# Local attention with a feed-forward part: the output projection ahead of the products with v, and the residual addition ahead of the normalization

## The edit

On TensorE all eight matmuls of `project_o` now come in one run, directly after the second half of the output's transposition and before the first products with v of the next tile; before, they were split in three runs between the products. On VectorE `add_attention` now stands before `normalize_o`. The amount of work and the waits stay the same.

```diff
@@ -1064,6 +1064,12 @@
                     turn_o(*lagged(i, t, 4), 1, live(i, t, 3))
 
 
+                if live(i, t, 4):
+                    if live(i, t, 2):
+                        wait(pe, v_ev, 2 * (g - 2) + 1)
+                    else:
+                        wait(pe, resid, g - 4)
+                    project_o(*lagged(i, t, 4), range(PAIRS))
                 if live(i, t, 3):
 
                     if ffn and t >= 1:
@@ -1071,16 +1077,6 @@
                     else:
                         wait(pe, onorm, 2 * (g - 4) + 2)
                     product(*lagged(i, t, 3), (0, 1, 2, 3))
-                if live(i, t, 4):
-                    if live(i, t, 2):
-                        wait(pe, v_ev, 2 * (g - 2) + 1)
-                    else:
-                        wait(pe, resid, g - 4)
-                    project_o(*lagged(i, t, 4), (0, 1))
-                if live(i, t, 3):
-                    product(*lagged(i, t, 3), (4, 5))
-                if live(i, t, 4):
-                    project_o(*lagged(i, t, 4), (2, 3))
                 if live(i, t, -1):
 
                     if live(i, t, 2):
@@ -1089,9 +1085,7 @@
                         wait(pe, rot, 4 * g + 4)
                     turn_x(*lagged(i, t, -1))
                 if live(i, t, 3):
-                    product(*lagged(i, t, 3), (6, 7))
-                if live(i, t, 4):
-                    project_o(*lagged(i, t, 4), (4, 5, 6, 7))
+                    product(*lagged(i, t, 3), (4, 5, 6, 7))
                 if ffn and t == 3:
 
                     if live(i, t, -1):
@@ -1365,10 +1359,10 @@
                     sum_squares(i, t, 1)
                 if live(i) or live(i - 2) and t == 0:
                     inverse_norms(i, t)
+                if live(i, t, 4):
+                    add_attention(*lagged(i, t, 4))
                 if live(i, t, 3):
                     normalize_o(*lagged(i, t, 3))
-                if live(i, t, 4):
-                    add_attention(*lagged(i, t, 4))
                 if live(i - 2) and t == 3:
                     add_ffn(i - 2)
```

## What the kernel has to compute

```python
DIM, DEPTH, HEADS, DIM_HEAD, WINDOW = 128, 6, 16, 64, 32

def attn_layer(x, Wqkv, qs, ksc, Wo):
    q, k, v = jnp.split(x @ Wqkv, 3, -1)            # then split into 16 heads
    q = l2norm(q) * qs
    k = l2norm(k) * ksc
    q = q * cos * scale + rotate_half(q) * sin * scale
    k = k * cos * inv + rotate_half(k) * sin * inv
    out = local_attention(q, k, v)                  # windows of 32, each also sees the window before
    return out.transpose(0, 2, 1, 3).reshape(b, n, INNER) @ Wo

def local_attention(q, k, v):
...
    attn = jax.nn.softmax(jnp.where(mask, -max, sim), -1)
    out = jnp.einsum('bhwij,bhwje->bhwie', attn, bv2)

def ffn_layer(x, g, bln, W1, b1, W2, b2):
    a, gate = jnp.split(layernorm(x) @ W1 + b1, 2, -1)
    return a * gelu(gate) @ W2 + b2
```

## Baseline

| | us |
|---|---|
| median of 3 executions | 2601.99 |
| lowest, highest | 2594.39, 2608.48 |
| profiled execution, its own time | 2584.38 |
| its span in the trace | 2582.6 |
| TensorE matmuls busy | 2211.5 (86%) |
| VectorE busy | 1954.5 (76%) |
| ScalarE busy | 1424.9 (55%) |
| GpSimd busy | 918.7 (36%) |

### One profiled run, no edit

One profiled execution on the slowest core, in us unless ns is written; L12 is line 12 of the kernel. 1 busy time (PEld: TensorE's weight loads), 2 busy tenths in 40 slices (PEclk: granted clock), 3 DMA queues, 4 the chain that ended last, 5 costly groups with the idle time before them and its releaser, 6 DMA issues. The chain is left out here.

```text
span 2582.6 us, 89519 instructions
## 1 busy us (share of the span) xinstructions
PE 2211.5 (86%) x33762; PEld 1444.3 (56%) x33762; DVE 1954.5 (76%) x4991; ACT 1424.9 (55%) x2938; POOL 918.7 (36%) x910
## 2 busy tenths in 40 slices
PE   3999899679988898889888988888888888898985
PEld 2555555436555555556555655555555555555663
DVE  7668788778877787778777877777777877787872
ACT  1546456245655565556555655566555655565664
POOL 0000000055444444444444444454444444444430
PEclk9999999789999999999999999999999999999997
DMA  3100000012322213222132222322122322212221
GB/s 102 62 1 1 1 1 1 0 32 63 91 64 53 54 49 99 62 54 55 50 96 62 59 55 52 89 65 61 50 56 56 93 64 53 54 49 64 57 66 38
DMA packets 119533, 137.68 MB, mean 53 GB/s; under 512 B 53844, under 2 KB 66520, under 8 KB 118376
## 3 DMA queue, kind: packets, MB, share of 16 engines
q1 hardware_dynamic: 119144, 131.97, 19.2%
HBM read 24.26 MB, written 1.09 MB: 10 GB/s over the span
## 5 line engine op out<-in xcount | busy, mean ns | idle before, releaser
L1391 POOL TENSOR_TENSOR b_qk<-b_rotA,b_rotB 128x512 f32<-128x512 f32 x384 | 487.1, 1271 | 517.2 <-DVE b_rotB L1243 515.9
L1399 POOL TENSOR_TENSOR b_qk<-b_qk,b_rn 128x512 f32<-128x512 f32 x384 | 388.2, 1042 | 556.3 <-DVE b_rn L194 556.3
L1238 DVE TENSOR_TENSOR b_rotA<-bank,tab 128x512 f32<-128x512 f32 x384 | 264.7, 689 | 378.7 <-ACT b_sq L1121 375.6
L888 PE MATMUL bank<-W,b_xT 128*128 (+1 forms) x768 | 451.9, 672 | 99.6 <-DVE y L1325 86.8
L1121 ACT ACTIVATE b_sq<-bank 128x512 f32<-128x512 f32 x384 | 229.7, 598 | 531.2 <-PE bank L888 530.8
L903 PEld LDWEIGHTS bank<-ident,b_qk 128*128 128x128 f32 x1536 | 206.7, 150 | 218.4 <-issue 196.8
L1243 DVE TENSOR_TENSOR b_rotB<-bank,tab 128x512 f32<-128x512 f32 x384 | 261.1, 680 | 0.0
L903 PE MATMUL bank<-ident,b_qk 128*128 128x128 f32 x1536 | 248.6, 288 | 11.5 <-POOL b_qk L1399 11.2
L992 PE MATMUL bank<-W,b_oT 128*128 (+1 forms) x1536 | 245.0, 292 | 7.1 <-ACT b_oT L1156 1.0
L963 PE MATMUL bank<-b_kT,b_qT 64*32 64x64 f32 x12288 | 188.7, 246 | 61.7 <-issue 61.5
L1251 DVE TENSOR_REDUCE b_ssq<-b_sq 128x16 f32<-128x1024 f32 x192 | 224.2, 1209 | 0.0
(11 more groups left out here) (155 smaller groups left out, 3761.4 us busy)
## 6 DMA issues: line engine op xcount, KB each, us to landing
b_vp<-b_v SPq DMA_DIRECT2D x576, 128.0 KB
b_vp<-b_v SPq DMA_DIRECT2D x336, 64.0 KB
W<-in_L_ffn_Wqkv SPq DMA_DIRECT2D x6, 1536.0 KB
bias<-bias_rows SPq DMA_DIRECT2D x4, 1024.0 KB, 10.1
W<-in_L_ffn_Wo SPq DMA_DIRECT2D x6, 512.0 KB
b_xs<-y SPq DMA_DIRECT2D x24, 128.0 KB
b_xs<-y SPq DMA_DIRECT2D x24, 127.0 KB
WF<-b_next_WF SPq DMA_DIRECT2D x5, 537.0 KB, 3.6
```

The costliest lines, as they stand in the source:

```text
L888: pe.matmul(PJ[j % 2][:, :], xT[:, t * P:(t + 1) * P], cols(W, i, WSZ, O_QKV + 512 * j, 512), start=True, stop=True).then_inc(qk_mm, 1)
L1238: dve.tensor_tensor(rotA[:, j % 2, :].rearrange("p (h d) -> p h d", d=DH), bank.rearrange("p (h d) -> p h d", d=DH), table(kind).unsqueeze ...
L1391: pool.tensor_tensor(qk[:, t % 2, j, :], rotA[:, j % 2, :], rotB[:, j % 2, :], ALU.add).then_inc(added, 1)
L1399: pool.tensor_tensor(half, half, scale, ALU.mult).then_inc(normd, 1)
```

## On the chip

The kernel now needs 1.6% more time.

| | before | after |
|---|---|---|
| median of 4 executions, us | 2601.25 | 2642.64 |
| lowest, highest, us | 2594.39, 2608.48 | 2633.16, 2651.48 |
| profiled execution, its own time, us | 2584.38 | 2649.57 |

The ratio is 1.0158, 95% interval 1.0106 to 1.021: the change makes the kernel slower. The granted TensorE clock was 0.945 in the profiled execution before and 0.948 after, so the clock is not the cause. Of the 65 us between the two profiled spans, 18 lie in stage A, which the change doesn't touch (the first q/k product of stage B starts at 513.0 us before and at 530.8 us after), so spans alone mislead here. Taken from the starts of the mask product, which opens each tile's slot, and averaged over 17 passes of the loop, one batch takes 86.5 us after and 84.8 us before: 1.75 us more, 42 us over 24 batches, close to the 41.4 us by which the medians differ.

What follows compares the result with a forecast made beforehand. It took stage B as a loop through TensorE, VectorE and ScalarE, none busy throughout. Boundary terms of about -0.1 us a batch (-2 us) plus 7 us of issue-gap credit gave some 4 us faster: 2598 us, range 2570 to 2634.

Steps and rivals of the forecast that it cites:

- The wait for the residual addition: At a tile's end TensorE's next first q/k product waits for VectorE's addition, 86.8 us in all; should nearly vanish.
- the second boundary: Between a batch's second and third tiles: a wait near 0.5 us saved against 0.62 us lost, -0.1 us.
- the first boundary: Between a batch's first and second tiles: ScalarE, with a 1.28 us table load, sets the next step; gain and loss about 0.
- a tile's end charged at three boundaries of four: TensorE 0.62 us later at each tile's end, counted at the second, third and fourth boundaries, lost whole at the fourth.
- what unsplit matmuls give back: On TensorE, the projection's eight matmuls in one run return perhaps 0.13 us of the 0.75 us hole per tile.
- the issue gaps: TensorE's short idle stretches for issue: the hole may swallow some, counted as +0.3 us a batch, 7 us.
- The rival that it named: Later input transposition delays ScalarE's exponentials, so next squares wait 0.7 us for three of four tiles: 50 us, 2650 us; slower 0.28.

## Afterwards

### Why the prediction was wrong

It forecast 2598 us and no visible change; the kernel took 2642.64 us, 1.6% more, above its range.

**The main cause.** The projection of a tile now stands directly behind the second half of the output's transposition on TensorE, and must wait for ScalarE to copy it: 0.83 to 0.93 us for each of 96 tiles, 81.8 us in all. Before, the first products with v filled that time; now it is a hole in TensorE's work. Four measurements carry this. The new order on TensorE alone gave 1.0197 of the time before, the new order on VectorE alone 0.9776. With the products' first half put back ahead of the projection, and all else of the change kept, the kernel took 0.9791. And with nothing but a wait for that copy added to the kernel that has VectorE's part alone, it took 1.0125, against 1.0161 for the whole change on the same chip. With the hole came more idle time on TensorE that no engine ends (issue), 61 us in all, told below.

**The wait for the residual addition.** The prediction said that it would nearly vanish. It did: 86.8 us before, none in the trace after, and 19.3 us with VectorE's part alone. VectorE's part alone gains 54 to 58 us; the prediction's sum had 0.5 us at the second boundary and 1.29 at the third for each batch, 43 us (the boundaries are those between the slots of a batch's four tiles). The direction was right and the size somewhat low. Its 0.5 is the wait of one pass of the loop:

```profile
1531.27 1.10 PE L888 MATMUL bank<-W,b_xT 128*128 x2 [0.50 <-DVE y L1325]
```

Over 17 passes the wait before was 1.45 us at the first boundary, 1.15 at the second and 1.26 at the third.

**The first step that failed: a tile's end charged at three boundaries of four.** The prediction put TensorE 0.62 us later at each tile's end, for the hole less what unsplit matmuls give back, and charged it for three tiles of four, 45 us in all. For one tile that was nearly right. From the second half of the output's transposition to the next mask product (or the feed-forward part's second product), without the stops for issue, TensorE takes 4.56 to 4.67 us before and 5.25 to 5.39 us after: 0.69 to 0.81 us later, 2.9 us a batch, 70 us over 24 batches; the unsplit matmuls give back about 0.12 us a tile of the hole. At the first boundary it was taken as free, since ScalarE's table load would set the next step; yet the first two slots, which that boundary parts, took 42.9 us together before, 42.2 with VectorE's part alone and 43.7 with the whole change.

**The second step that failed: the issue gaps.** The prediction gave the hole 0.3 us a batch of credit for swallowing some. They grew instead. In the trace after, idle time for issue ahead of products, mask and scores rose from 111.2 us (5.6 + 44.1 + 61.5) to 172.3 us (11.3 + 40.6 + 120.4); over 17 passes it rose from 5.4 to 7.9 us a batch. This is the largest of the misses. On TensorE's own account a batch is rid of the wait for the addition (3.9 us), and pays for the later ends of its tiles (2.9 us), the stops for issue (2.5 us) and 0.2 us of a wait for ScalarE's copy of the normalized rows: 1.8 us more by this sum, where the slots measure 1.75. Between VectorE's part alone and the whole change, TensorE's new order costs 3.8% of 2601 us, about 100 us; the prediction's sum had 45 us for the tiles' ends, less 7 us of credit.

Why the gaps grew is not shown by a run of its own. What the runs fit is that before, the time that TensorE waited for the addition, and the slower projection matmuls between the products, lay where the code would otherwise have run short; with 128 products and 64 scores nearly in one run, it stops inside the scores. With the addition put back behind the normalization the same idle time was 142.7 us (9.2 + 37.9 + 95.6), and with the products' first half put back ahead of the projection 112.0 us (0.4 + 42.1 + 69.5). How much of the loss the hole and the stops bring each by itself isn't settled: the kernel with VectorE's part and the added wait has a few new stops, too, and between it and the whole change lie 0.36%, within the intervals. The dense run without any hole wasn't tried.

**The rival that it named.** Later exponentials and table loads on ScalarE were to hold back the next squares, for 2650 us. The time came out near, but not for that reason. The first half of the mechanism is there: in the third and fourth slots the first square starts 0.90 and 1.32 us after its q/k product's end, where the kernel before had 0.12 us in both, and VectorE waits for it. In one fourth slot after the change:

```profile
1587.81 1.28 ACT L1185 ACT_TABLE_LOAD   x1
...
1589.33 0.60 ACT L1115 ACTIVATE b_sq<-bank 128x512 f32<-128x512 f32 x1
...
1590.16 0.69 DVE L1232 TENSOR_TENSOR b_rotA<-bank,tab 128x512 f32<-128x512 f32 x1 [1.29 <-ACT b_sq L1115]
```

But it doesn't reach TensorE, whose q/k products wait 10.4 us for VectorE's rotations after the change and 9.3 us before. In all, VectorE waited 386.3 us for the squares, against 375.6 us before.

**A batch by its slots.** Averages over 17 passes of the loop, us from mask product to mask product; in the last column the products' first half is back ahead of the projection, and the rest of the change is kept:

| slot | before | after | VectorE's part alone | hole filled |
|---|---|---|---|---|
| first | 21.54 | 22.37 | 21.54 | 21.18 |
| second | 21.32 | 21.33 | 20.68 | 20.77 |
| third | 18.38 | 18.53 | 17.39 | 17.49 |
| fourth | 23.53 | 24.28 | 22.27 | 22.44 |
| batch | 84.77 | 86.52 | 81.87 | 81.88 |

After less before, the slots read as if the first and the fourth tile paid and the others broke even. The column with VectorE's part alone shows that in all four TensorE's order takes 0.65 to 2.0 us, and that the vanished wait hides most of it in the second, third and fourth. Single slots are good to about 0.3 us only: a second execution of the whole change, on another chip, took 22.04, 21.62, 18.43 and 23.95 us.

### What to carry to other kernels

When an engine's order is changed to release another engine earlier, look at what the moved work itself waits for: work that needs a fresh copy from another engine wants something independent between; here 64 product records (0.86 us) covered a hole of 0.83 to 0.93 us a tile. Split a change that touches two engines and price each part by itself; here one part gained 2.2% and the other turned that into a loss of 1.6%. A wait that vanishes is worth its time only until the next thing that ran under it, on the same engine, comes to light.

### What the runs showed of the hardware

TensorE can stop in the middle of straight code, as it would if its instructions came too late. These stops inside products and scores recur at the same record of the loop, some in all 17 passes looked at and some in 12 or 15 of them, 120 to 127 matmul records apart or a multiple of that, while products run at about 13 ns each (64 in 0.86 us). When 48 records were put in ahead of them, the stops moved back by 48 or 49 records in the program. At the loop's edge the two stops, 2.40 and 2.17 us in the pass shown after the change, come at the mask and one score later:

```profile
1609.82 0.77 PE L952 MATMUL bank<-masks,identb 128*128 128x512 bf16 x2 [2.40 <-issue]
1610.52 0.31 PE L963 MATMUL bank<-b_kT,b_qT 64*32 64x64 f32 x1
1613.01 1.17 PE L963 MATMUL bank<-b_kT,b_qT 64*32 64x64 f32 x63 [2.17 <-issue]
```

The profile's instruction queue moved 5.05 MB in 308 packets in every run, 16.4 KB a packet. The Trainium skill says in "Runtime: NRT & Kernel Launch", section "Instruction fetch mechanics", that code is refilled in blocks of 16 KiB while the current one runs, and that crossing a block's edge is mostly hidden. The packets agree with the block's size; if the stops are such edges, which their spacing suggests and no run shows directly, an edge is not always hidden here: in the whole change 120.4 us of idle time in 87 stretches stand ahead of scores, the loop's edges among them.

Where TensorE ran faster through the records ahead of the fourth slot's place, it stopped there more often. The 244 records ahead of it took 5.5 us in the whole change, which stopped there in all 17 passes, 7.3 us with VectorE's part and the added wait (10 of 17), and 7.5 us with VectorE's part alone and 8.6 us before, which never stopped there. One number for the time that the code takes to come doesn't fit all runs: with the products' first half put back ahead of the projection they took 7.5 us, too, and it stopped in 2 of 17.
